# Unit partitions reordered to (row, expert), and every eighth pair's gating product moved to GpSimd

## The diff under test

The 128 partitions of a unit are laid out as (row of 32, expert of 4) in place of (expert, row). `w1` is permuted while GpSimd splits it, `gate_sel` while it is copied, `w2` in its load. A spread load keeps its source (four expert rows of DRAM) and its 128 destination partitions, but the repeated axis is now the outer one: 32 outer parts of four rows in place of four outer parts of 32 copies. The products of pairs 7, 15, 23, ... (24 of 192, always a second pair) are done by GpSimd with a semaphore of its own, and GpSimd's steps for later gate tiles are issued by pair rather than in a block. One semaphore is merged into another (`s_y2` into `s_late`).

```diff
+        def by_row(cols):
+            return cols.rearrange("p (i e r) -> p i r e", e=4, r=SH)
...
-            split(pool, 4 * n, split_in[:, n, 0:cols], split_out[:, :, 0:cols])
+            split(pool, 4 * n, by_row(split_in[:, n, 0:cols]),
+                  split_out[:, :, 0:cols].rearrange("p n (i r e) -> p n i r e", r=SH, e=4))
...
-                pool.tensor_copy(gate_sel[:, 4 * n:4 * n + 4, :].rearrange("p c m -> p (c m)"),
-                                 split_in[0:PARTS * 32, 1 + n, :]).then_inc(s_split, 1)
+                pool.tensor_copy(gate_sel[:, 4 * n:4 * n + 4, :].rearrange("p c (r e) -> p c r e", e=4),
+                                 by_row(split_in[0:PARTS * 32, 1 + n, :])).then_inc(s_split, 1)
...
+        def on_pool(p):
+            return p % 8 == 7
+        def dve_products(p):
+            return p + 1 - (p + 1) // 8
+        def product_made(eng, p):
+            if on_pool(p):
+                eng.wait_ge(s_up, p // 8 + 1)
+            else:
+                eng.wait_ge(s_ug, dve_products(p))
...
-            sp.dma_start(w2[:, :, :, :], io["w2"]).then_inc(s_w1s, 16)
+            sp.dma_start(w2[:, :, :, :].rearrange("p c s k -> p (c s k)"),
+                         io["w2"].rearrange("(e r) c s k -> r e (c s k)", r=SH)).then_inc(s_w1s, 16)
...
                 if g >= RING:
-                    sp.wait_ge(s_ug, 2 * (g - RING) + 2)
+                    product_made(sp, 2 * (g - RING) + 1)
                 row = 32 * hh + 4 * i
                 src = gate_dram[c][sq, row:row + 4].rearrange("r k t -> r (k t)")
-                sp.dma_start(spread_gates(g).rearrange("p k t -> p (k t)"), spread(src, 1, 32)).then_inc(s_sg[g % RING], 16)
+                sp.dma_start(spread_gates(g).rearrange("p k t -> p (k t)"), spread(src, 0, SH)).then_inc(s_sg[g % RING], 16)
...
-                dve.wait_ge(s_ua, p + 1)
+                if not on_pool(p):
+                    dve.wait_ge(s_ua, p + 1)
...
+            def product(p):
+                g = p // 2
+                pool.wait_ge(s_ua, p + 1)
+                pool.wait_ge(s_sg[g % RING], 16 * (g // RING + 1))
+                if g >= 2:
+                    pool.wait_ge(s_u2, g - 1)
+                at = 4 * (g % 2) + 2
+                pool.tensor_tensor(gated[:, at:at + 2, 0:WIDE[g // NG]], act_out[p % 4][:, :, 0:WIDE[g // NG]],
+                                   spread_gates(g), ALU.mult).then_inc(s_up, 1)
+            last = (s_g2, FIRST)
+            for p in range(6 * NG):
+                for step, at, made in ((shifted_scores, 4, s_sh), (scaled, 10, s_gn), (parts, 16, s_g2)):
+                    t = beside(p, at)
+                    if t:
+                        pool.wait_ge(*last)
+                        step(t)
+                        last = (made, t + 1)
+                if on_pool(p):
+                    pool.wait_ge(*last)
+                    product(p)
+                    last = (s_up, p // 8 + 1)
```

More of the change, by code:

```diff
@@ L652, in tower @@
         s_late = sem("s_late_weights_loaded")
-        s_y2 = sem("s_slot_outputs_loaded")
         s_lam = sem("s_lambda")
@@ L696, in tower @@
         s_ug = sem("s_unit_gated")
+        s_up = sem("s_unit_gated_by_pool")
         s_u2 = sem("s_unit_summed")
@@ L733, in gather @@
                     sp.dma_start(y2[64 * e + at:64 * e + to, :, :],
-                                 y_dram.rearrange("s (p e) d -> e s p d", e=2)[e, at:to]).then_inc(s_y2, 16)
+                                 y_dram.rearrange("s (p e) d -> e s p d", e=2)[e, at:to]).then_inc(s_late, 16)
             for g in range(2, GROUPS + 1):
@@ L945, in step @@
                         mm.then_inc(s_wo, 1)
-            pe.wait_ge(s_late, 64)
-            pe.wait_ge(s_y2, 64)
+            pe.wait_ge(s_late, 128)
             for j in range(QP):
@@ L1704, in gate_pair @@
                 if g:
-                    pe.wait_ge(s_ug, 2 * (g - 1) + 1)
+                    product_made(pe, 2 * (g - 1))
                 for j in range(2):
@@ L1733, in expert_out @@
                     if j % 2 == 0:
-                        pe.wait_ge(s_ug, 2 * g + j // 2 + 1)
+                        product_made(pe, 2 * g + j // 2)
                     mm = pe.matmul(P[32 * j:32 * j + 32, 6 + sq, 0:WIDE[c]], w2[:, hh * (CH // 2) + i, 4 * sq + j, :],
@@ L1844, in mlp_act @@
                 if g >= 2:
-                    act.wait_ge(s_ug, p - 3)
+                    product_made(act, p - 4)
                 cols = WIDE[g // NG]
@@ L1962, in mlp_dve @@
                 cols = WIDE[g // NG]
-                dve.wait_ge(s_ua, p + 1)
[L1964 to L1972, removed]
-                at = 4 * (g % 2) + 2 * x
-                dve.tensor_tensor(gated[:, at:at + 2, 0:cols], act_out[p % 4][:, :, 0:cols], by, ALU.mult).then_inc(s_ug, 1)
+                at = 4 * (g % 2) + 2 * x
+                if not on_pool(p):
+                    dve.wait_ge(s_ua, p + 1)
+                    if x:
+                        dve.wait_ge(s_sg[g % RING], 16 * (g // RING + 1))
+                        by = spread_gates(g)
+                    else:
+                        dve.wait_ge(s_bc, g + 1)
+                        by = P[:, 4:6, 0:cols]
+                    if g >= 2:
+                        dve.wait_ge(s_u2, g - 1)
+                    dve.tensor_tensor(gated[:, at:at + 2, 0:cols], act_out[p % 4][:, :, 0:cols], by,
+                                      ALU.mult).then_inc(s_ug, 1)
                 t = beside(p, 3)
```

## The computation

```python
z = jnp.einsum('nd,sdr->nsr', xf, P)                  # 8 segments of 16
scores = jnp.einsum('nsr,smr->nsm', z, C)             # 64 experts a segment
topv, topi = jax.lax.top_k(scores, K)                 # K = 4
w = jax.nn.softmax(topv, axis=-1)
h = jax.nn.gelu(jnp.einsum('nsr,nskrh->nskh', z, W1[sidx, topi]) + b1[sidx, topi])   # 32 hidden rows an expert
yl = jnp.einsum('nskh,nskhr->nskr', h, W2[sidx, topi]) + b2[sidx, topi]
comb = jnp.einsum('nskr,nsk->nsr', yl, w).reshape(xf.shape[0], S * R)
out = jax.nn.gelu(comb @ G1 + g1b) @ G2 + g2b
```

## Where the time went without the edit

| | before |
|---|---|
| median of 3 runs | 1053.68 us (1050.76 to 1054.1) |
| profiled execution, time | 1052.36 us |
| profiled execution, span | 1050.6 us |
| PE (TensorE matmul) busy | 805.5 us, 77% |
| DVE (VectorE) busy | 515.5 us, 49% |
| ACT (ScalarE) busy | 354.4 us, 34% |
| POOL (GpSimd) busy | 130.6 us, 12% |
| chain that ended last, largest shares | PE 34%, DMA 29%, DVE 17% |
| of it loads of spread gates (early<-gate_dram) | 13% |

### Profiler output for the unedited kernel

The page is one execution under the profiler, slowest core; times in us unless marked ns, Lnnn a source line. Parts: engine busy times, 40 slices in busy tenths (PEclk is TensorE's granted clock), DMA queues, the critical chain, the costliest instruction groups (busy, mean ns, idle before and its releaser), DMA issues.

```text
span 1050.6 us, 16101 instructions
## 1 busy us (share of the span) xinstructions
PE 805.5 (77%) x6224; PEld 423.5 (40%) x6224; DVE 515.5 (49%) x1307; ACT 354.4 (34%) x604; POOL 130.6 (12%) x174
## 2 busy tenths in 40 slices
PE   5989898888877857988988447777677766777764
PEld 3667677444433324766666222222222212212112
DVE  4756665111111015777768726556456554444445
ACT  0333232221112003343344236536355453434320
POOL 0033033000000003031303212102102110000001
PEclk8978775698899667898989759999899998999995
DMA  8501000199999981000450462322322223222211
GB/s 304 209 25 36 1 1 2 55 420 423 429 422 424 393 173 53 2 23 17 60 68 2 138 112 101 109 102 99 123 102 104 105 101 112 102 101 102 101 74 36
DMA packets 39987, 140.93 MB, mean 134 GB/s; under 512 B 4847, under 2 KB 17459, under 8 KB 35699
## 3 DMA queue, kind: packets, MB, share of 16 engines
q1 hardware_dynamic: 39926, 140.12, 38.1%
HBM read 132.01 MB, written 6.28 MB: 132 GB/s over the span
## 4 chain that ended last, share of the span: by engine, by line
PE 34%; DMA 29%; DVE 17%; issue 8%; ACT 5%; SPq 5%; POOL 1%; DVEq 0%; POOLq 0%
DMA early<-gate_dram 13%; DMA stream<-in_fc_dram 13%; DVE work L1974 5%; PE P L371 5%; PE P L1735 5%; ACT work L1848 3%; PE P L443 3%; SPq L1624 3%; PE P L1696 3%; PE P L819 2%; DMA early<-in_patches_dram 2%; PE P L414 2%; PE P L1153 2%; PE P L427 2%; DVE work L508 1%
## 5 line engine op out<-in xcount | busy, mean ns | idle before, releaser
L1735 PE MATMUL P<-work 128*32 128x384 f32 (+1 forms) x768 | 159.3, 518 | 91.9 <-DVE work L1974 91.8
L1848 ACT ACTIVATE work<-P 128x768 f32<-128x768 f32 (+1 forms) x144 | 115.3, 826 | 109.4 <-PE P L1696 106.2
L1696 PE MATMUL P<-stream 99*128 99x384 bf16 (+1 forms) x384 | 100.4, 345 | 7.4 <-DMA stream<-z_dram 6.2
L1735 PEld LDWEIGHTS P<-work 128*32 128x32 f32 x768 | 27.1, 109 | 186.4 <-DVE work L1974 154.4
L1974 DVE TENSOR_TENSOR work<-work,P 128x768 f32<-128x768 f32 (+1 forms) x96 | 93.1, 970 | 16.3 <-PE P L1708 16.3
L1974 DVE TENSOR_TENSOR work<-stream,early 128x768 f32<-128x768 f32 (+1 forms) x48 | 47.3, 986 | 97.8 <-ACT work L1848 65.9
L1974 DVE TENSOR_TENSOR work<-work,early 128x768 f32<-128x768 f32 (+1 forms) x48 | 47.2, 983 | 87.8 <-ACT work L1848 53.9
L1848 ACT ACTIVATE stream<-P 128x768 f32<-128x768 f32 (+1 forms) x48 | 39.7, 828 | 88.0 <-PE P L1696 85.6
L1696 PEld LDWEIGHTS P<-stream 99*128 99x128 bf16 x384 | 30.0, 99 | 89.5 <-issue 63.0
L612 POOL TENSOR_SCALAR work<-work 101x4 f32<-101x4 f32 x12 | 2.7, 229 | 507.2 <-DVE work L602 507.2
L1708 PE MATMUL P<-early,middle 96*128 96x384 bf16 (+1 forms) x192 | 50.3, 344 | 18.8 <-DMA early<-stream 13.8
(11 more groups left out here) (258 smaller groups left out, 1315.9 us busy)
## 6 DMA issues: line engine op xcount, KB each, us to landing
stream<-in_fc_dram SPq DMA_DIRECT2D x16, 2304.0 KB
stream<-in_fc_dram SPq DMA_DIRECT2D x16, 1536.0 KB, 17.3
early<-gate_dram SPq DMA_DIRECT2D x64, 384.0 KB
early<-gate_dram SPq DMA_DIRECT2D x32, 416.0 KB
stream<-in_fc_dram SPq DMA_DIRECT2D x16, 768.0 KB, 18.8
early<-in_patches_dram SPq DMA_DIRECT2D x4, 888.0 KB, 5.0
stream<-w_dram SPq DMA_DIRECT2D x6, 512.0 KB
work<-in_w_dram SPq DMA_DIRECT2D x1, 2048.0 KB
```

Of the source, the lines that this page charges most:

```text
L1696: mm = pe.matmul(P[:, j, 0:WIDE[c]], w1s[:, seg, (hh * (CH // 2) + i) * 128:(hh * (CH // 2) + i + 1) * 128], zs[:, seg, part_of(c)], start ...
L1735: mm = pe.matmul(P[32 * j:32 * j + 32, 6 + sq, 0:WIDE[c]], w2[:, hh * (CH // 2) + i, 4 * sq + j, :], gated[:, 4 * (g % 2) + j, 0:WIDE[c]], ...
L1848: act.activation(act_out[p % 4][:, :, 0:cols], P[:, 2 * x:2 * x + 2, 0:cols], ACT.Gelu_apprx_tanh).then_inc(s_ua, 1)
```

## A guess before measuring

Spread-gate loads were taken to bound the unit stage, then TensorE's 292.3 us busy; with some 10 us at chunk boundaries and 15 to 20 us for tile work, a stage near 324 us, 76 less: 978 us, range 956 to 1003.

## Timing with the edit

Change in run time: -13.4%.

The changed kernel takes 910.09 us (median, 905.46 to 915.68) where the kernel before took 1052.22 us in the same comparison: a ratio of 0.8655, 95% interval 0.8598 to 0.8712. That is 142 us less.

What follows compares the result with a forecast made beforehand.

Steps and rivals of the forecast that it cites:

- What bounded the units: Unit stage: each unit costs what its spread-gate load costs, units 4.16 us apart; four outer parts fill only four DMA engines.
- GpSimd's products: Second-pair products moved to GpSimd: about 1.6 us against 1.0 on VectorE, 24 times; little cost, VectorE relieved by 24 us.
- The load's cost: Spread load with 32 outer parts: throughput cost falls from about 4 us to about 1, hidden by the ring of four buffers.
- The releaser that could not be: VectorE's 2.2 us idleness before second-pair products: the named gelu was finished one unit earlier, so the wait is for the load.
- The next limit: Unit stage with faster loads: TensorE limits next, 292.3 us busy in the 400 us stage, giving a stage near 324 us.
- The idleness kept: TensorE in the unit stage: not all 108 us of idleness comes back; chunk boundaries and tile work keep some.
- 10 us at the chunk boundaries: Two chunk boundaries of the unit stage: twelve staging transfers hold up the loads and keep some 10 us of TensorE's idleness.
- the gate tiles' work: Tile work on VectorE and ScalarE beside the units: keeps perhaps 15 to 20 us of TensorE's idleness.
- The rival with four engines' pace kept: Spread loads stay at four engines' pace, units keep 4 us, GpSimd's products add 0.6 us each: about 1068 us; slower 0.04.

## Looking back

### Why the direction was right and the size was wrong

- **What bounded the units: right, and it is the main cause of the gain.** The prediction said that each unit cost what its spread-gate load cost, since a transfer whose outermost dimension had four parts kept four DMA engines full while the others rested. Before, the stage moved 103 GB/s at a DMA share of 0.28 of 16 engines, and late in the stage units came 4.16 us apart. The packets of that trace bear the step out: from 905 to 954 us, a stretch with no other work than units, exactly four were in flight for 84% of the time, five to seven for the rest, and never fewer than four. After the change, from 832 to 872 us, 9.4 were in flight on average, and 16 or more for 30% of the time. With 32 outer parts a load lands in 3.4 to 3.8 us and the stage takes 256 us in place of 400. With the loads changed alone the kernel took 899.56 us against 1053.06; with the old layout kept and each load merely cut into four transfers of 32 outer parts, 904.22; with GpSimd's products alone, 1051.55, no difference. So the outer parts of the transfer did all of it. The load's cost was put at about 1 us; with all products on VectorE the late units of 2.00 us had a DMA share of 0.69, which makes about 1.4 us of all 16 engines (an estimate), still less than the unit. By the Trainium skill, "DMA: Bandwidth & Descriptors", section "Rules for kernel authors", an outermost dimension of fewer than 16 confines a transfer to at most that many engines; the trace agrees, with four packets in flight for four outer parts.

- **The releaser that could not be: right.** The prediction set aside the gelu that the trace named ahead of the second product, because that gelu was done a unit earlier. The 2.2 us of idleness vanished with the faster loads, and with the product on GpSimd and the old loads the trace named the load itself as what ended 201.0 of GpSimd's 212.8 us of idleness ahead of these products.

- **The next limit: this step failed.** The prediction took TensorE's 292.3 us of busy time as work that must remain, and forecast a stage of 324 us: 292 us and 32 us of idleness kept. TensorE's busy time fell to 233.3 us, 59 us less, with the same instructions. All of it is the sum with `w2`: 159.3 us before, 100.3 after. Its matmuls write four groups of 32 output partitions side by side; when a wait splits a unit's eight in two halves, each half takes 0.89 us, and all together take 0.91 (at 416 columns). The late load caused the split: with the loads made faster and all products on VectorE those sums took 93.5 us. That this busy time was no floor is shown without the faster load: when TensorE waited for both products of a unit first, in the kernel before, those sums took 101.8 us and the kernel 1052.84 us against 1053.06. The Trainium skill, "TensorE: Matmul & The Clock Gate", section "Part 3: Packing small matmuls — row/col tiling", has matmuls on different tiles of the array run concurrently; the 0.91 us for eight agrees.

- **The idleness kept: too large.** The forecast stage of 324 us holds 32 us of idleness, though the terms named for it, 10 us at the chunk boundaries and 15 to 20 for the gate tiles' work, add up to 25 to 30; 256 - 233.3 = 22.7 us were left. The 59 us and these 9 make up the 68 us between the stage forecast (324) and measured (256). At the two chunk boundaries TensorE waited 2.97 and 3.32 us for staged transfers, 6.3 us in place of 10. The 15 to 20 us for the gate tiles' work on VectorE and ScalarE could show as waits of TensorE for gelus and for VectorE's products, and these came to 7.0 and 2.7 us. Another 4.4 us went to GpSimd's products, and about 1.4 to the staging of the first chunk.

- **GpSimd's products: said to cost little either way, with 24 us of relief for VectorE. Missed.** They were put at 1.6 us each, scaled from 512 elements in 1.04 us, and take 1.84 us at 768 elements and 2.00 at 832. On those units TensorE's sums wait for the second half and take 1.33 us, and the unit 2.42 us (859.40 to 861.82) where others take 2.00 (861.82 to 863.82). 24 x 0.42 = 10 us (an estimate from the units of 416 columns) is about the distance between 910.09 us and the 899.56 us of the kernel with all products on VectorE. TensorE's rows of the whole stage come to the same size: there the sums with `w2` were busy 93.5 us in place of 100.3, and the 4.4 us of waiting for GpSimd were gone. The two ratios' intervals (0.8598 to 0.8712 and 0.8507 to 0.8580) do not touch, though the two kernels were not timed in one comparison. The 24 us taken off VectorE bought nothing, since without that relief it still kept pace: late in the stage it was busy 43.29 of 46 us and TensorE all 46. The Trainium skill, "GPSIMD Engine Reference", section 3.1, puts elementwise work with two inputs at about twice VectorE's time; the 1.84 us against 0.97 for the same product on VectorE in the kernel before agree.

- **The rival with four engines' pace kept: did not happen.** It assumed that the loads would stay at the pace of four DMA engines because the copies of one source row serialise. At the same bytes the stage moved 161 GB/s in place of 103, and 190 late in it.

### What to carry to other kernels

When a broadcast or replicated load goes slowly at a low share of the DMA engines, look at the count of the transfer's outermost dimension first; cutting it into a few transfers with many outer parts is a small edit that tests the idea, and here it brought all of the gain without a new layout. Before you take an engine's busy time as the next floor, look whether a wait splits work that would otherwise run side by side: the same eight matmuls were 1.78 us in two halves and 0.91 together. Before you move work to an idle engine, look whether the engine relieved is the limit: here it was not, and the slower second half on the path cost about 0.42 us each time.

### What the runs showed of the hardware

Four matmuls that fill two of four groups of 32 output partitions took 0.89 us, eight that fill all four 0.91 us, both at a granted clock of 1.00. TensorE's clock fell in the run where only its wait was merged: the mean granted clock of the 400 us was 0.79, between the two levels of 1.2 and 2.4 GHz, against 0.97 before. There a unit of about 4.2 us held one denser burst of matmuls and one longer idle stretch, 2.1 us ahead of the sums where the kernel before had 1.3. The granted clock went to and fro between the two levels: 0.51 from 908 to 915 us, where two hidden matmuls took 0.81 to 0.90 us, and 1.00 from 916 to 924 us, where they took 0.52 to 0.53. The kernel's time did not change (1052.84 us against 1053.06), because TensorE was not its limit.

Loads whose transfers had four outer parts kept four DMA packets in flight and no more than seven, at 101 GB/s; with 32 outer parts the stage moved 161 GB/s, and 204 late in it with all products on VectorE.
